# Dense down products in side banks, three chunks in the second layer, older sequences first, four row slots and six y buffers

### What does this kernel compute?

```
x = x + 0.5 * ffn(layernorm(x))     # routing r = 0..15, one for each sequence
x = x + attn(layernorm(x))          # attention n = 0..15
x = x + 0.5 * ffn(layernorm(x))     # routing r = 16..31

ffn: scores = sigmoid(x @ router.T); pick 2 of 4 groups, then 4 of 16 experts for a token
     routed = sum over the picked experts of w_e * (silu(x @ gate_e.T) * (x @ up_e.T)) @ down_e.T
     shared = the same with two experts that every token uses, weight 1
attn: q, k by two-layer MLPs with softplus, v, g by one layer; linear attention over 16 heads
      of 16, normalised, gated by g, then one projection
```

### What was edited?

- `CHUNKS` of the second layer: `(7, 7)` becomes `(5, 5, 4)`; the first layer keeps `(4, 6, 6)`.
- The down products of dense units are pieces of their own, `dense_down`, and go to a side bank instead of the one down bank. Their sums release the side bank. `silu` and the plan's hidden ring know the new counter.
- Ranks: attention pieces and their gathers get 0.9 + 0.01 n, and routing pieces 16 + n the same (both 1 before); gathers and combines of the second layer's sums get 1.4 (1 before). Tiles stay at 1.2, shared units at 1.5, dense units at 1.6.
- `RING_X` 3 to 4, `RING_Y` 8 to 6.

```diff
-CHUNKS = ((4, 6, 6), (7, 7))
+CHUNKS = ((4, 6, 6), (5, 5, 4))
-RING_X = 3
+RING_X = 4
-LATE, FILL, LAST = 1.5, 1.2, 1.6
+OLDER, PER_SEQ = 0.9, 0.01
+LATE, FILL, LAST, SUMS = 1.5, 1.2, 1.6, 1.4
-RING_Y = 8
+RING_Y = 6
...
+    MIDDLE = ("gather", "combine", "statsA", "normA", "turnA", "xta_hi", "xta_lo", "proj", "gelu", "second", "add_bias",
+              "absolute", "exp", "ln", "finish", "kv", "kv_mask", "z", "mix", "apply", "gate_out", "regroup", "ot", "out",
+              "residual", "gproj", "gate_bias", "gate_gelu")
+    ROUTING = ("stats", "norm", "xs_hi", "xs_lo", "turnR", "xtf_hi", "xtf_lo", "logits", "sigmoid", "scores", "groups",
+               "experts", "rank", "slots", "scatter")
     TAKES = dict(turnA=2, proj=2, second=2, gproj=1, kv=1, z=1, apply=2, regroup=2, out=2, turnR=2, logits=1,
-                 rank=1, turn_w=1, small=1, turn_tab=1)
+                 rank=1, dense_down=1, turn_w=1, small=1, turn_tab=1)
...
+                 dense_sum=("dense_down", ("dense_done",), lambda k, b: 2 * (k + 1)),
...
-        self.h_freed_by[g] = "down", (g, 1)
+        self.h_freed_by[g] = ("dense_down", (i, unit[2], 1)) if kind == "dense" else ("down", (g, 1))
         for b in range(2):
+            if kind == "dense":
+                e = unit[2]
+                piece("dense_down", (i, e, b), ("prod", g), *[("dense_down", (i, e, 0))] * b)
+                piece("dense_sum", (i, e, b), ("dense_down", (i, e, b)),
+                      ("dense_sum", (i, e - 1, b)) if e else ("shared_sum", (i, b)))
+                continue
...
+        n = key[0] if isinstance(key, tuple) else key
+        if name in self.MIDDLE:
+            return SUMS if n >= SEQS else OLDER + PER_SEQ * n
+        if name in self.ROUTING and n >= SEQS:
+            return OLDER + PER_SEQ * (n - SEQS)
...
+            def dense_down(key):
+                r, e, b = key
+                g = plan.units.index(("dense", r, e))
+                pe.wait_ge(prod_done, g + 1)
+                side_is_free(pe, "dense_down", key)
+                for j in range(2):
+                    c = slice((2 * b + j) * P, (2 * b + j + 1) * P)
+                    last = pe.matmul(side("dense_down", key)[:, j * D:(j + 1) * D], h[:, g % RING_H, c], dn[:, e, :],
+                                     start=True, stop=True)
+                last.then_inc(dense_downed, 1)
```

More of the change, by code:

```diff
@@ L103 @@
         SP=dict(wload=0.5, load=0.5, store=0.5, zero_rows=1.0, xload=2.6, ystore=0.5),
-        PE=dict(turn_w=0.5, small=0.4, turnR=0.95, logits=0.75, rank=0.25, turn_tab=0.3, gate=1.36, up=1.36, down=0.89,
+        PE=dict(turn_w=0.5, small=0.4, turnR=0.95, logits=0.75, rank=0.25, turn_tab=0.3, gate=1.36, up=1.36, down=0.89, dense_down=0.89,
                 turnA=0.95, proj=2.65, second=3.5, gproj=1.36, kv=1.85, z=0.5, apply=1.85, regroup=0.95, out=4.4),
@@ L114 @@
     TABLE = dict(sigmoid=("exp", "gelu", "silu"), silu=("silu",), gelu=("gelu",), gate_gelu=("gelu",), exp=("exp",), ln=("ln",))
-    RANK = dict(down=0, silu=0, yev=0, prod=0, rootR=0, rootA=0)
+    RANK = dict(down=0, dense_down=0, silu=0, yev=0, prod=0, rootR=0, rootA=0)
     EARLY = ("stats", "norm", "xs_hi", "xs_lo", "turnR", "xtf_hi", "xtf_lo", "logits", "sigmoid", "scores", "groups",
              "experts", "rank", "slots", "weights")
+    MIDDLE = ("gather", "combine", "statsA", "normA", "turnA", "xta_hi", "xta_lo", "proj", "gelu", "second", "add_bias",
[3 more added lines that the diff above has]
+               "experts", "rank", "slots", "scatter")
     TAKES = dict(turnA=2, proj=2, second=2, gproj=1, kv=1, z=1, apply=2, regroup=2, out=2, turnR=2, logits=1,
-                 rank=1, turn_w=1, small=1, turn_tab=1)
+                 rank=1, dense_down=1, turn_w=1, small=1, turn_tab=1)
     GIVES = dict(xta_lo=("turnA", ("xta_lo_done",) * 2, lambda k, b: 2 * k + b + 1),
@@ L339, in unit_pieces @@
                 self.evicts.append(("yev", t))
[L340 to L343, removed]
             else:
@@ L684, in macaron @@
         shared_done = sem("shared_done")
+        dense_downed = sem("dense_downed")
         dense_done = sem("dense_done")
@@ L824, in macaron @@
         unit_of_pair = plan.unit_of_pair
-        evicted = dict(yev=yev_done, shared_sum=shared_done, dense_sum=dense_done)
         def quarters(n, b):
@@ L1061, in down @@
                 if before is not None:
-                    per = 2 if before[0] == "dense_sum" else 1
-                    pe.wait_ge(evicted[before[0]], per * (nth(*before) + 1))
+                    pe.wait_ge(yev_done if before[0] == "yev" else shared_done, nth(*before) + 1)
                 for j in range(2):
@@ L1070, in down @@
                         last = pe.matmul(dst, h[:, g % RING_H, c], w, start=True, stop=True)
-                    elif kind == "dense":
-                        c = slice((2 * b + j) * P, (2 * b + j + 1) * P)
-                        last = pe.matmul(dst, h[:, g % RING_H, c], dn[:, plan.units[g][2], :], start=True, stop=True)
                     else:
@@ L1184, in _ @@
             plan.walk(dict(turn_w=turn_w, small=small, turnR=turnR, logits=logits, rank=rank, turn_tab=turn_tab,
-                           gate=gate_, up=up, down=down, turnA=turnA, proj=proj, second=second_, gproj=gproj,
+                           gate=gate_, up=up, down=down, dense_down=dense_down, turnA=turnA, proj=proj, second=second_, gproj=gproj,
                            kv=kv_, z=z, apply=apply, regroup=regroup, out=out_))
@@ L1257, in silu @@
                 if g >= RING_H:
-                    act.wait_ge(down_done, nth(*plan.h_freed_by[g - RING_H]) + 1)
+                    name, key = plan.h_freed_by[g - RING_H]
+                    act.wait_ge(dense_downed if name == "dense_down" else down_done, nth(name, key) + 1)
                 act.activation(h[:, g % RING_H], gate_ps[g % GATES][:], ACT.Silu, scale=INV_W).then_inc(silu_done, 1)
@@ L1621, in dense_sum @@
                 r, e, b = key
-                k = nth("down", (plan.units.index(("dense", r, e)), b))
-                dve.wait_ge(down_done, k + 1)
+                dve.wait_ge(dense_downed, nth("dense_down", key) + 1)
                 if e:
@@ L1630, in dense_sum @@
                     part = rows(stay_of(r))[:, t, :]
-                    dve.scalar_tensor_tensor(out=part, in0=down_ps[k % DOWNS][:, j * D:(j + 1) * D],
+                    dve.scalar_tensor_tensor(out=part, in0=side("dense_down", key)[:, j * D:(j + 1) * D],
                                              scalar=dense_comb[:, DENSE.index(r), t, e:e + 1], in1=part,
```

### What did one profiled run look like?

The page is one execution under the profiler, slowest core; times in us unless marked ns, Lnnn a source line. Parts: engine busy times, 40 slices in busy tenths (PEclk is TensorE's granted clock), DMA queues, the critical chain, the costliest instruction groups (busy, mean ns, idle before and its releaser), DMA issues.

```text
span 1935.6 us, 36012 instructions
## 1 busy us (share of the span) xinstructions
PE 1704.7 (88%) x11275; PEld 1281.1 (66%) x11275; DVE 1073.8 (55%) x3258; ACT 915.0 (47%) x1419; POOL 1044.9 (54%) x1185
## 2 busy tenths in 40 slices
PE   5668998988999999999979999999876998999872
PEld 4446776766767777877857777777654776765431
DVE  5775747643455565556556456556546652336664
ACT  5334444424656566565556656656534642321100
POOL 2677767777124644644553454464466543315576
PEclk9889999999999999999999999999988999999995
DMA  9939999999637846876755685686235799984444
GB/s 306 328 136 243 261 247 233 254 246 276 164 88 192 211 133 154 210 188 142 192 156 144 169 219 143 175 221 163 92 107 131 172 245 244 224 212 125 134 151 140
DMA packets 538462, 366.17 MB, mean 189 GB/s; under 512 B 360983, under 2 KB 501422, under 8 KB 538286
## 3 DMA queue, kind: packets, MB, share of 16 engines
q1 hardware_dynamic: 492018, 237.97, 51.0%
q0 software_dynamic: 46080, 125.89, 21.3%
q10 hardware_dynamic: 188, 0.03, 0.0%
HBM read 96.37 MB, written 183.50 MB: 145 GB/s over the span
## 4 chain that ended last, share of the span: by engine, by line
PE 50%; POOL 20%; issue 10%; DVE 10%; SPq 4%; DMA 3%; ACT 3%; POOLq 0%; DVEq 0%; ACTq 0%
POOL xd L1396 10%; PE bank L1070 9%; POOL yg L1410 8%; PE bank L923 6%; PE bank L925 6%; PE bank L924 6%; PE bank L1115 4%; PE bank L1077 3%; DVE xb L1648 2%; SPq L904 2%; PE bank L1013 2%; PE bank L1014 2%; PE bank L1018 2%; PE bank L1176 2%; DMA xtp<-xd 2%
## 5 line engine op out<-in xcount | busy, mean ns | idle before, releaser
L1396 POOL DMA_INDIRECT xd<-xs,idx x480 | 482.1, 1004 | 414.8 <-DVE picked L1547 227.1
L1410 POOL DMA_INDIRECT yg<-yd,idx x480 | 468.0, 975 | 286.1 <-issue 144.3
L923 PE MATMUL bank<-xtp,gu_hi 128*128 128x256 f16 x1280 | 351.7, 275 | 26.7 <-DMA xtp<-xd 20.0
L1070 PE MATMUL bank<-dn,h 128*128 x1280 | 338.7, 388 | 29.8 <-ACT ybuf L1266 12.9
L925 PE MATMUL bank<-xtp,gu_lo 128*128 128x256 f16 x1280 | 351.5, 275 | 0.0
L924 PE MATMUL bank<-xtp,gu_hi 128*128 128x256 f16 x1280 | 351.4, 274 | 0.0
L1266 ACT ACTIVATE ybuf<-bank 128x512 f32<-128x512 f32 x320 | 190.5, 595 | 331.5 <-PE bank L1070 330.1
L1608 DVE SCALAR_TENSOR_TENSOR h<-bank,h 128x512 f32<-128x512 f32 x256 | 176.6, 690 | 291.8 <-PE bank L925 206.6
L1259 ACT ACTIVATE h<-bank 128x512 f32<-128x512 f32 x256 | 151.5, 596 | 339.6 <-PE bank L925 142.9
L1070 PEld LDWEIGHTS bank<-dn,h 128*128 128x128 f32 x1280 | 228.3, 193 | 71.3 <-issue 39.9
L1648 DVE SCALAR_TENSOR_TENSOR xb<-yg,comb,xb 128x256 f32<-128x256 f32 x480 | 195.2, 479 | 76.2 <-DMA yg<-yd,idx 75.7
(11 more groups left out here) (214 smaller groups left out, 2837.2 us busy)
## 6 DMA issues: line engine op xcount, KB each, us to landing
yd<-ybuf SPq DMA_DIRECT2D x320, 256.0 KB
xr<-xb SPq DMA_DIRECT2D x30, 512.0 KB
xb<-xr SPq DMA_DIRECT2D x30, 512.0 KB, 4.8
xd<-yg SPq DMA_DIRECT2D x3, 4096.0 KB, 15.0
xb<-in_attn_x_dram SPq DMA_DIRECT2D x16, 512.0 KB, 5.9
out_dram<-xb SPq DMA_DIRECT2D x16, 512.0 KB
xd<-xs,idx POOLq DMA_INDIRECT x480
yg<-yd,idx POOLq DMA_INDIRECT x480
```

The lines of the kernel that those rows point to most:

```text
L923: pe.matmul(out_ap, a_hi, b_hi, start=(i == 0), stop=False)
L1070: last = pe.matmul(dst, h[:, g % RING_H, c], w, start=True, stop=True)
L1396: pool.indirect_dma_start(out=xd[buffer_of[q]][:, :], out_offset=bass.IndirectOffsetOnAxis(ap=idx[:, r % SEQS, t, k:k + 1], axis=0), in_=x ...
L1410: pool.indirect_dma_start(out=yg[:, half, t % 2, j].bitcast(U32), out_offset=None, in_=yd[buffer_of[q]][:, :], in_offset=bass.IndirectOffs ...
```

### How fast was the old version?

| | |
|---|---|
| median of 3 runs | 1937.09 us (1934.26 to 1945.69) |
| the profiled execution | 1937.59 us, its span 1935.6 us |
| mean granted TensorE clock | 0.962 |
| PE busy | 1704.7 us (88%) |
| DVE, ACT, POOL busy | 1073.8 (55%), 915.0 (47%), 1044.9 us (54%) |
| DMA queues, share of 16 engines | SP's 51.0%, POOL's 21.3% |

### What did the forecast say?

PE's work bounds 1040 to 1392 us; a lack of tiles and the tail hold 93 of its 231 us idle. 1935.6 + 34.9 - 28 - 9 - 5 - 45 - 3 + 2 = 1882.5, forecast 1885, range 1845 to 1940.

### Did it help?

The kernel now needs 4.0% less time.

The changed kernel takes 1859.36 us (median of 4 runs, 1856.65 to 1862.28) against 1935.67 for the kernel before in the same measurement: ratio 0.9598, 95% interval 0.9559 to 0.9638. The profiled execution took 1862.28 us, its span 1860.5. The forecast was 1885, its range 1845 to 1940.

A forecast was written before the change was run, and what follows sets the result against it.

The forecast's parts named there:

- rival C: Attention loop, start and last chunk: small idle times shrink too and dense units fill load waits; 1850 us, chance 0.09.
- More tiles: Second layer: chunks of 5, 5, 4 make 16 tiles, 8 pairs, more on PE; +34.9 us.
- The two gaps: Stretches short of tiles, 1392 to 1495 and 990 to 1040 us, fill up: -28 and -5 us.
- The tail: After the last tile: 64 gathers remain, dense units become the end, 145 us (130 to 154) instead of 190; -45 us.
- The slow clock: In the gap from 1392 to 1495 us: full clock instead of 0.87; -9 us.
- Fourth slot at 0: Row slots: a second-layer sum can hold one while three stay for the attention loop; priced at 0.
- Ranks at 0: Order of pieces: ranks only settle ties, PE's work stays the same while tiles are on hand; 0.
- Six y buffers: Stores of y tiles: six buffers cover 12 us, eight 16; ACT waits 0 to 10 us, taken as +2.
- Loads: 1560 to 1746 us: PE waits 0.49 us a pair for loaded tiles, last chunk has 24 pairs; -3 us.
- rival A: End of the span: tiles bunch there and the saving is spent on DMA; 1922 us, chance 0.20.
- Rival B: Attention loop: sums' gathers on POOL hold it up, costing time beyond 73 us a sequence; 1966 us at 82, chance 0.14.

The follow-up runs named there:

- e2: The changed kernel with the second layer's chunks back at 7, 7: 1884.27 us, 0.9756 of the kernel before.
- e3: The changed kernel with the dense units' downs back in the one down bank: 1885.02 us, 0.9748 of the kernel before.
- e7: The changed kernel with three row slots instead of four, still six y buffers: 1921.69 us, 0.9894 of the kernel before.
- e12: The changed kernel with three row slots and the sums' rank back at 1: 1917.73 us, 0.9894 of the kernel before.
- e1: The kernel before with only the second layer's chunks changed to 5, 5, 4: 1893.52 us, ratio 0.9781.
- e4: The changed kernel with all new ranks (attention, routing, sums) back at 1: 1895.80 us, 0.9778 of the kernel before.
- e8: The changed kernel with only the first layer's gathers back at rank 1: 1862.85 us, 0.9603 of the kernel before.
- e6: The changed kernel with the sums' rank back at 1, attention and routing ranks kept: 1851.66 us, 0.9528 of the kernel before.
- e11: The kernel before with only four row slots and six y buffers: 1965.23 us, ratio 1.0125.
- e5: The changed kernel with attention and routing ranks back at 1, sums' rank kept at 1.4: 1911.91 us, 0.9869 of the kernel before.
- e9: The changed kernel with the sums' rank at 1, five row slots and four y buffers: 1882.28 us, 0.9675 of the kernel before.

### Why was the prediction right, point by point?

**The number: right, in part by luck.** 1859.36 us is inside 1845 to 1940, but below the forecast's own range of 1865 to 1916, between the forecast and rival C (1850). That own range was also added up wrongly: with its terms it is 1870 (1885 - 15) to 1920 (1885 + 9 + 8 + 18). And the sum put nothing on the slot and on the ranks. Taken out of the changed kernel one at a time, the chunks are worth 25 us, the side banks 26, the ranks 36 and the slot 62 (by the medians). That is twice the 76 us gained, so none of them has a price of its own, and a sum that charges all to the chunks and the banks came near the time without having its parts right.

**More tiles: right.** 1344 records.

**The two gaps: right.** No stretch without tiles, clock 0.97 to 1.00 from 700 us to the last tile. With chunks of 7 and 7 they return (e2, where the kernel takes 25 us more). The last tile was forecast at 1737 (1882.5 less the tail of 145) and came at 1731.

**The tail: the mechanism right, the term mis-sized.** I took 145 us from a span of 130 to 154; it was 129.3, ended by a dense sum and a store, and "late next is DVE" was right in kind: 11.5 us of waits for products. The 145 are 28 units at 4.9 us and 8 us behind them. Only 26 units were left, since six of the 32 and not four were done ahead of the last tile; that makes 10 of the 16 us. The other 6 are a pace of 4.7 us a unit: I discounted a wait that the trace showed in full (24.5 us) and whose cause the change takes away. So it is luck that e3's tail, 154 us with one bank, is just my upper end: that was 28 units at 5.2 us and 8 us behind them, e3 has 26 at 5.6 and the same 8. These 16 us are most of the 22 between my sum and the span; the last tile, 6 us earlier although two more dense units stand ahead of it, is the rest.

I also read the old tail's clock of 0.86 too simply. The same view of the kernel before, in the tail's three parts:

```profile
1746.00:1890.00 144.00, 118.02 (x510) 65.56 (x507) 95.16 (x218) 15.87 (x27) 88.46 (x91) 0.98 0.44 134
1890.00:1909.00 19.00, 10.22 (x20) 5.87 (x20) 10.08 (x26) 0.00 (x0) 14.43 (x16) 0.52 0.52 155
1909.00:1936.00 27.00, 0.00 (x0) 0.00 (x0) 9.56 (x24) 0.00 (x0) 14.17 (x14) 0.50 0.43 130
```

Up to 1890 us the clock is 0.98, with 15.9 of the 24.5 us of waits for the bank in it. It is low where PE runs out of dense units, and for the last 27 us PE has nothing to do while the gathers end. The 28 units themselves took 163 us, 5.8 each, as in e3 (151 us to its last dense sum for 26). So the old tail loses its 60 us in three steps: 27 us of gathers alone, some 10 for two units done earlier, 25 for the bank.

**The slow clock: undercounted.** I priced it in the gap alone, 9 us. Over the whole span it gives back some 18 of the 27 us by which PE's busy time is shorter for the same work.

**Fourth slot at 0: wrong as a price, right as a condition.** I wrote that without it sums would have to displace attention, and priced it at nothing beside the rest. Attention isn't displaced in e7; sums are put off into the tail. Of the 45 us that I gave the tail, none would have come with three slots and these ranks (tail 190 to 192, e12 and e7), and with three slots and the old ones 18 came (172, e1). I had counted "four sequences remain" as a property of the chunks; it is one of chunks and slots together.

**Ranks at 0: wrong.** "PE's work stays the same, so 0 as long as tiles are on hand." Tiles were on hand in e4 and it lost 36 us. From 600 to 1500 us PE waits 17.6 us for products ahead of tile downs in e4 and 7.9 in the changed kernel, and over the whole span it is idle for 21 us more and busy for 19 us more, at a mean clock of 0.969 against 0.979. That profile is of e4's slowest execution, 1902 us; its others took 1890 to 1896 us at 0.972 to 0.979, so the clock isn't the main part. Which order of which pieces does it stays open: neither the start of attention (e8) nor the sums (e6) is it.

**Six y buffers: right, and a little lucky.** 1.9 us of waits; I had taken 2 of 0 to 10. Other kernels with six buffers show more, 9.3 us in e11, 14.8 in e6, the fastest, and 19.4 in e5.

**Loads: right in direction, too small.** From 1560 us to the last tile PE waits 7.3 us for loaded tiles, 14.4 before, so 7 us less where I had put 3; in all it is 11.1 us, 20.0 before; the DMA share is 1.01 from 1560 to 1731, and rival A's bunching didn't come, since attention's end stayed at 1566.

**Rival B** needed a pace beyond 73 us: it was 70.9 on average over all intervals, with POOL at 52% from 700 to 1450, since sums hardly enter the loop: the first output is stored at 1438 us. That the row slots keep them out, which my rival had not seen, is argued: with five slots (e9) it is 1398 us.

**Rival C** is nearest in time, and parts of it are in the trace. Attention starts sooner, the first residual at 502 us and not 533, though by the ranks and not by the slot (504 with three slots, e7), and six dense units, not four, are done ahead of the last tile. The loop's idle time hardly shrinks: from 700 to 1390 us it is 22.9 us, 25.7 before.

### What carries over to other kernels?

Where work is released in chunks, the chunk size sets two things at once, how long the bound engine can run dry before the next release and how much is left after the last one; padding that costs 35 us can be worth it for both. A resource whose holders stay deep into the tail (here the rows of the dense sequences) leaves fewer for everyone else there, so count it in that stretch and not on average. Parts that were tuned together must be priced together: the slot and the buffers alone made this kernel 1.2% slower, and without the slot the rest of the change kept a quarter of its gain. Before a busy share or a clock is read as a rate, split the stretch where the engine runs out of work: the old tail's 0.86 was 0.98 and 0.50.

### What did the runs show of the hardware?

With the one bank PE lost more than its waits for it, and a part of that was the granted clock of TensorE. In the tails of e3 and the changed kernel the same 26 units and 64 gathers took 25 us more where PE waited 18.3 us for the bank in eighteen waits of at most 1.1 us. Of the 25 us, 17 are idle time (33 against 16) and 8 are longer busy time: the granted clock was 0.92 in the one and 0.99 in the other. The two levels are 1.2 and 2.4 GHz, so 0.92 is a sixth of that stretch at the lower.

The lower level was granted in four places of e3's tail. One is the stretch from 1790 to 1797 us (0.61), where PE waited 4.4 us for a product and not for the bank. At the other three, 1764 to 1768 (0.57), 1808 to 1812 (0.58) and 1870 to the end (0.50), no wait of the 10 us before was longer than 1.1 us. The last one shows its price, by the same four matmul records of a dense down just before and just after the fall:

```profile
1868.22 1.10 PE L1084 MATMUL bank<-dn,h 128*128 128x256 f32 x4 [1.06 <-DVE xb L1642]
1870.38 2.05 PE L1084 MATMUL bank<-dn,h 128*128 128x256 f32 x4 [1.06 <-DVE xb L1642]
```

Such waits did not always go with a fall. From 1812 to 1860 us of e3 there are three of them, 3.0 us in all, at a clock of 1.00, and in the tail of the kernel before there are sixteen up to 1890 us, 15.9 us in all, at 0.98. So how much of the 8 us is due to the waits for the bank isn't shown.
